# Moving the statistics and normalisations of the first token tiles to other substeps in a fused layer norm, linear attention and dense layer

**Profile.** The page is one execution under the profiler, slowest core; times in us unless marked ns, Lnnn a source line. Parts: engine busy times, 40 slices in busy tenths (PEclk is TensorE's granted clock), DMA queues, the critical chain, the costliest instruction groups (busy, mean ns, idle before and its releaser), DMA issues.

```text
span 1524.4 us, 29320 instructions; the slowest of 8 cores (1516.5 to 1524.4 us)
## 1 busy us (share of the span) xinstructions
PE 1451.2 (95%) x9117; PEld 671.0 (44%) x9296; DVE 750.4 (49%) x1283; ACT 947.2 (62%) x1721; POOL 63.9 (4%) x82
## 2 busy tenths in 40 slices
PE   4988899999999999889999999999999999999998
PEld 2444454555555555533444444444444444444443
DVE  4265666666666663365444434444443443444432
ACT  5264465656656665667666666666666667666781
POOL 3000000000000000000000000000000000000000
PEclk9999999999999999999999999999999999999999
DMA  9865485555545532422223313323331331333131
GB/s 194 208 172 156 143 200 161 169 162 178 162 152 178 165 133 98 84 77 91 76 97 118 118 56 111 118 71 103 112 122 50 118 118 65 109 111 104 43 111 70
DMA packets 71844, 186.17 MB, mean 122 GB/s; under 512 B 8432, under 2 KB 16624, under 8 KB 69904
## 3 DMA queue, kind: packets, MB, share of 16 engines
q1 hardware_dynamic: 43408, 108.09, 22.2%
q0 software_dynamic: 28288, 76.19, 18.5%
HBM read 142.95 MB, written 50.39 MB: 127 GB/s over the span
## 4 chain that ended last, share of the span: by engine, by line
PE 85%; DMA 5%; DVE 4%; issue 3%; ACT 1%; DVEq 0%; ACTq 0%; SPq 0%; POOLq 0%
PE ps L616 14%; PE ps L621 14%; PE ps L608 13%; PE ps L465 12%; PE ps L472 12%; PE ps L589 7%; PE ps L571 4%; PE ps L411 4%; PE ps L437 3%; DMA xtok<-x_rows 2%; DMA rows_scratch<-rr 1%; DVE stat L666 1%; DMA W<-wk 1%; DMA rb<-rows_scratch 1%; PE ps L524 1%
## 5 line engine op out<-in xcount | busy, mean ns | idle before, releaser
L923 ACT ACTIVATE kp<-ps 128x512 bf16<-128x512 f32 x512 | 269.9, 601 | 145.0 <-PE ps L411 144.9
L858 DVE TENSOR_TENSOR yflat<-ps,rb 64x512 bf16<-64x512 f32 x256 | 175.7, 686 | 265.6 <-ACT rb L1012 263.0
L1007 ACT ACTIVATE rb<-ps 64x512 f32<-64x512 f32 x256 | 151.8, 593 | 215.5 <-PE ps L589 215.0
L997 ACT ACTIVATE kp<-ps 128x512 bf16<-128x512 f32 x512 | 264.9, 605 | 7.3 <-PE ps L571 4.2
L472 PE MATMUL ps<-W,xn 128*128 128x512 bf16 x976 | 248.1, 379 | 14.1 <-DVE yflat L712 5.5
L465 PE MATMUL ps<-xn,W 128*128 128x512 bf16 x979 | 250.7, 386 | 9.4 <-DMA W<-wk 3.4
L621 PE MATMUL ps<-yflat,W 128*128 128x512 bf16 x995 | 258.1, 379 | 1.5 <-issue 0.6
L589 PE MATMUL ps<-kp,xtok 128*128 128x512 bf16 x510 | 193.2, 379 | 2.1 <-DVE yflat L858 0.7
L1012 ACT ACTIVATE rb<-rb 64x512 f32<-64x512 f32 x256 | 161.3, 630 | 39.6 <-ACT rb L1007 3.4
L878 DVE SCALAR_TENSOR_TENSOR ctxacc<-ps,bsum_sb,xb 128x512 f32<-128x512 f32 x128 | 96.1, 750 | 134.6 <-PE ps L621 131.2
L621 PEld LDWEIGHTS ps<-yflat,W 128*128 128x128 bf16 x1024 | 96.4, 98 | 129.6 <-issue 19.9
(11 more groups left out here) (61 smaller groups left out, 1122.6 us busy)
## 6 DMA issues: line engine op xcount, KB each, us to landing
xb<-xT POOLq DMA_DIRECT2D x16, 2048.0 KB, 14.4
outT<-ctxacc SPq DMA_DIRECT2D x128, 256.0 KB, 2.0
xtok<-x_rows SPq DMA_DIRECT2D x14, 2048.0 KB, 12.6
xb<-xT SPq DMA_DIRECT2D x28, 1024.0 KB, 17.6
xn_scratch<-xn POOLq DMA_DIRECT2D x32, 512.0 KB, 5.6
xn<-xn_scratch POOLq DMA_DIRECT2D x8, 1024.0 KB, 9.2
xflat<-xn_scratch POOLq DMA_DIRECT2D x8, 1024.0 KB, 9.1
rb<-rows_scratch SPq DMA_DIRECT2D x14, 512.0 KB, 6.2
```

Of the source, the lines that this page charges most:

```text
L858: ve.tensor_mul(yT[t % 2][sl, h // 2, :], NUM[H % 2][sl, :], rb[sl, 2 + (H // 2) % 2, :]).then_inc(v_y, 1)
L923: ac.activation(kp[n % 8][:], KF[n % 4][:], AF.Exp).then_inc(a_kp, 1)
L997: ac.activation(kp[m % 8][:], QF[m % 4][:], AF.Exp).then_inc(a_qp, 1)
L1007: ac.activation(rb[o:o + 64, (H // 2) % 2, :], NUM[H % 2][64 - o:128 - o, :], AF.Ln, bias=1e-6).then_inc(a_ln, 1)
```

**Timings so far.**

| what | value |
|---|---|
| time, median of 3 runs | 1526.56 us (1525.52 to 1527.47) |
| profiled execution, its time | 1525.95 us |
| its span on the slowest core | 1524.4 us |
| spans of the 8 cores | 1516.5 to 1524.4 us |
| PE busy | 1451.2 us, 95% |
| DVE busy | 750.4 us, 49% |
| ACT busy | 947.2 us, 62% |
| granted TensorE clock, mean of the core | 0.996 |

**Task.**

```python
xn = layernorm(x)                                   # no scale, no bias
q, k, v = [(xn @ W + b) per head] ; 16 heads of 64
q_prime, k_prime = exp(q @ wq_feat), exp(k @ wk_feat)   # 256 features
k_sum   = k_prime.sum(over tokens)
context = einsum('bnhf,bnhd->bhfd', k_prime, v)
attn    = einsum('bnhf,bhfd->bnhd', q_prime, context) / (q_prime . k_sum + 1e-6)
ffn     = xn @ W.T + b + (xn @ V_r) @ C.T
out     = x + attn @ Wproj + bproj + ffn
```

**Modification.** The eight statistics pieces of tile 2 are spread behind the V evictions 2 to 6 of tile 0 instead of 5 to 7, its moments come before the last V eviction, and its 1/std and mean row stand ahead of period 1 instead of at substep 1 of it. The statistics of tile 3 stand one by one at substeps 24 to 31 of period 1, instead of all eight in one block at substep 0 of period 2; its 1/std is taken at substep 0 and its mean row at substep 2 of period 2 (4 and 5 before). The normalisations of tiles 2, 3 and 4, one piece every second substep, start at substeps 8, 10 and 6 of periods 1, 2 and 3 instead of 14, 14 and 8. The statistics of tiles 4 and 5 keep their places (from substep 15 of period 2 and 7 of period 3).

```diff
             for g in range(8):
                 v_out(0, g)
-                for k in {5: (0, 1, 2), 6: (3, 4, 5), 7: (6, 7)}.get(g, ()):
+                for k in {2: (0,), 3: (1, 2), 4: (3, 4), 5: (5, 6), 6: (7,)}.get(g, ()):
                     stats(2, k)
-            moments(2)
+                if g == 6:
+                    moments(2)
+            mean_row(2)
             for s in range(1, NT):
 
-                a0 = {1: 14, 2: 14, 3: 8}.get(s, 0)
+                a0 = {1: 8, 2: 10, 3: 6}.get(s, 0)
                 for i in range(32):
-                    if s == 1 and i == 1:
-                        mean_row(2)
-                    if s == 2 and i == 0:
-                        for k in range(8):
-                            stats(3, k)
+                    if s == 1 and i >= 24:
+                        stats(3, i - 24)
+                    if s == 1 and i == 31:
                         moments(3)
-                    if s == 2 and i == 5:
+                    if s == 2 and i == 2:
                         mean_row(3)
...
-            late = {1: (2, 1), 2: (3, 4)}
+            inv_std(2)
+            late = {1: (NT, 0), 2: (3, 0)}
```

**Outcome.** The edit hardly moved the run time (-0.48%).

The changed kernel takes 1518.58 us (median of 4 runs, 1518.05 to 1519.05) against 1526.05 us of the kernel before (median of 4, 1525.52 to 1527.47): 7.5 us less, ratio 0.9952 with a 95% interval of 0.9939 to 0.9965. All times in this document are medians over the runs in which neither die of the chip lay behind at a lower granted clock, since that lengthens a run whatever the kernel.

The account below looks back on a forecast made before the run. TensorE was taken to bound nearly the whole kernel, but to wait in periods 1 to 3 for VectorE and ScalarE, held by the mean-row round trip. 3 + 1.4, about 4.4 us, gave 1522.2 us, range 1518.5 to 1526.3 us.

Parts of the forecast that it names:

- the sum of 4.4 us: Whole kernel: 3 us from period 3 starting sooner plus 1.4 us from one normalisation in period 3.
- 2 us would come back: Period 1: first exponentials no longer wait for 1/std of tile 2, behind most of a 3.2 us wait; 2 us back.
- The mean row of tile 2 would come 3 us sooner: Tile 2: mean row about 3 us sooner, broadcast near 80.5 instead of 83.7 us, VectorE waiting some 4 us at substep 8.
- The last V eviction of period 1 would come 3.5 us later than before: End of period 1: VectorE is the bound and pays tile 3's statistics (4.84 us) inside; last V eviction about 3.5 us later.
- the mean row of tile 3 2 us sooner: Period 2: the block at its head is gone, so the mean row of tile 3 comes some 2 us sooner.
- Period 3 would start 3 us sooner: Period 2: most of TensorE's 5.5 us wait for V evictions was there; period 3 expected to start 3 us sooner.
- One normalisation ahead of the statistics of tile 5: Period 3: one normalisation ahead of the 12.87 us wait for tile 5's token rows, worth 1.4 us where VectorE bounds afterwards.
- Later periods would keep the lead: After period 3: later periods run at TensorE's pace and keep the lead of about 4.4 us.
- The way to be slower: Periods 1 and 2: wait at substep 8 delays evictions, VectorE stays bound, 3.5 us never recovered: 1530 us; slower 0.09.

Follow-up runs that it names:

- the part for tile 2 alone: Kernel before, with only tile 2's statistics behind V evictions 2 to 6, moments before the last, 1/std and mean row ahead of period 1: 1521.40 us.

**Why the prediction was right, and which size was off.**

The main cause of the measured 7.5 us is that the statistics of tile 2 end sooner. Their mean row comes 3.3 us sooner (mean of the cores), which shortens two paths that run side by side: the rows and their broadcast, and the exponentials of period 1 with TensorE behind them. With the statistics, the 1/std and the mean row of tile 2 moved alone, the kernel took 1521.4 us beside 1525.7 us of the kernel before, 4.3 of the 7.5 us. The other some 3 us come from the statistics of tile 3 and the sooner starts of the normalisations together: with the starts of tiles 2 to 4 put back the changed kernel took 1522.7 us, with the statistics of tile 3 put back 1520.7 us. How much of the gain is waits and how much is TensorE's clock, which fell behind waits less often after the change, no run separates; an estimate from the granted clock puts the clock's part at 2.3 us at most.

- Faster was forecast, with 1522.2 us and a range of 1518.5 to 1526.3 us; measured were 1518.58 us, 0.08 us inside its lower end. The mechanism held, and the sum of 4.4 us was too small.
- The exponentials of period 1 would no longer wait for the 1/std of tile 2, and 2 us would come back. The wait of TensorE did fall from 3.2 to 0.8 us. But this was no gain of its own: with the 1/std moved behind the fourth exponential and the mean row left late, this wait fell to 1.3 us, the kernel took 1529.40 us beside 1529.45 us of the kernel before, and VectorE waited 3.15 to 5.41 us for the broadcast (0 to 2.62 us before). The prediction listed the 2 us beside the sooner mean row without asking which of the two ends last.
- The mean row of tile 2 would come 3 us sooner, its broadcast near 80.5 us, and VectorE would wait some 4 us for it at substep 8. This was right: 3.3 us sooner, the first normalisation at 79.7 us (mean of the cores), a wait of 2.6 to 4.4 us.
- The last V eviction of period 1 would come 3.5 us later than before, and the mean row of tile 3 2 us sooner. **This term was mis-sized.** Measured were 2.3 us later and 3.9 us sooner. VectorE had the same work from its first normalisation to that mean row in either order, 22.2 us after the change and 22.3 us before, so a start 3.8 us sooner came out whole at the mean row of tile 3. With the part for tile 2 alone, and the statistics of tile 3 still in a block at the head of period 2, that mean row came at 101.9 us too. The order does count where it leaves VectorE idle: with the normalisations started at substep 8 and the block left there, VectorE waited 1.69 us for TensorE at the end of period 1, and the mean row came at 104.8 us.
- Period 3 would start 3 us sooner. It started 5.4 us sooner (last V eviction of period 2, mean of the cores). To the 3.9 us the earlier start of the normalisations of tile 3 added 1.7 us, where 1 us was counted: they end at substep 24 instead of 28, and from there VectorE is no longer behind TensorE. With that start alone put back to 14, the stretch from the fourth to the last V eviction of period 2 took 9.74 us instead of 8.06. The clock isn't behind this stretch: near 125 us it had fallen to 0.50 on 5 of the 8 cores before the change and fell on none after, but with the statistics of tile 3 alone put back it fell there on 7 cores, and the stretch was still 8.16 us.
- One normalisation ahead of the statistics of tile 5 would be worth 1.4 us. Right: from the first to the fourth V eviction of period 3 it took 7.13 instead of 8.54 us, and with that start alone put back to 8 they took 8.54 us. The end of period 3 gave back 0.55 us of it, which was not counted. The largest wait of TensorE in the part changed, for a context sum that stands behind these statistics, was left as it was (4.1 us before, 4.0 after).
- Later periods would keep the lead: at the end of period 4 it is 6.3 us, in the whole spans 6.6 us by the mean of the cores. The last microsecond of the measured time, a smaller distance of the slowest core from the mean, was not forecast and its cause wasn't sought.
- The way to be slower, that VectorE stays the bound and period 1 is never made up, did not come. It has a grain of truth: with the statistics of tile 3 moved into period 1 but the normalisations left at substeps 14, 14 and 8, TensorE waited 5.8 us at the turn to period 2 for V evictions (2.2 us with the whole change), and the kernel took 1.3 us more than with the part for tile 2 alone.

**What to carry to other kernels.**

Where an in-order engine starts a round trip through memory that comes back to itself (statistics, rows out, broadcast, next rows), the moment at which the first link is issued sets the later ones; a link that was made 3.3 us sooner in the first period was worth 4.3 us here, as TensorE's wait beside it went too. A large wait in the list of waits can be worth nothing when a second chain ends beside it: free it alone and look at which wait takes its place. Work of one engine costs the same in any order as long as the engine never stands idle, so put it where the engine would wait (here the statistics of tile 3 fill 1.69 us at the end of a period), and end it before the next critical evictions begin. Two moves can be worth something only together, so put them back one by one.

**What the runs showed of the hardware.**

The wait for the exponentials held TensorE of the kernel before for more than its 3.2 us on most cores. Windows of core 1 of the kernel before, behind that wait (window, length, busy time of TensorE and instructions, then the other engines, granted clock, DMA share, GB/s):

```profile
74.00:75.00 1.00, 0.53 (x8) 0.36 (x8) 0.26 (x1) 0.38 (x2) 0.00 (x0) 1.00 0.15 4
...
76.00:77.00 1.00, 1.00 (x7) 0.52 (x6) 0.00 (x0) 1.00 (x3) 0.00 (x0) 0.50 0.00 0
77.00:78.00 1.00, 1.00 (x7) 0.52 (x6) 0.00 (x0) 0.01 (x1) 0.00 (x0) 0.50 0.00 0
```

The same core with the part for tile 2 alone, where that wait is 0.8 us:

```profile
74.00:76.00 2.00, 2.00 (x23) 1.11 (x22) 0.84 (x2) 1.14 (x3) 0.00 (x0) 1.00 0.53 98
76.00:78.00 2.00, 2.00 (x27) 1.23 (x27) 0.19 (x1) 1.59 (x4) 0.00 (x0) 1.00 1.08 309
```

The granted clock stood at 0.50, the 1.2 GHz level, about a microsecond after TensorE had resumed, and 7 matmuls were done in a microsecond where 23 to 27 were done in two at 1.00, the 2.4 GHz level. From the second to the third group of key features it was 4.35 us before and 2.86 us with the part for tile 2 alone (mean of the cores), so 1.5 us. The clock fell so on 7 of the 8 cores, after the same wait of 3.2 us; core 6 stayed at 1.00. Core 6 had no gain from that: its first normalisation came 27.1 us after its first V eviction, in the mean of the 8 cores it was 26.6 us, and it waited 2.62 us for the broadcast there, more than any other core. With the exponentials freed and the mean row left late the fall near 75 us was absent on all 8 cores, and the time was the same. The Trainium skill, "TensorE: Matmul & The Clock Gate", section "What's actually happening", says that the throttled state is the default and that activity releases it; the fall on 7 cores agrees with this, and core 6 shows that a wait of this length need not bring it.

The change did not remove such falls, it made them fewer. Near 85 us, behind the wait for a V eviction held by the broadcast, the clock fell on 6 of 8 cores after the change (on core 1 behind a wait of 2.05 us), and on none before; near 125 us it fell on 5 cores before and on none after. Over 60 to 250 us the mean granted clock was 0.96 to 0.99 on the cores before and 0.97 to 0.99 after, 0.969 and 0.981 in their mean. An estimate from these: 0.012 of 190 us is 2.3 us of full clock, the most that the clock can have to do with the 6.6 us, and less where TensorE was not what the others waited for.

The write of a tile's two rows, 4 KB, took 2.38 us in the chain after the change (core 1), 3.96 us in that of before (core 6):

```profile
73.40 3.96 DMA rows_scratch<-rr
```

For tile 2 it took 1.54 to 4.09 us over the cores after the change and 2.25 us in the mean, from issue to landing. The Trainium skill, "DMA: Bandwidth & Descriptors", section "Anatomy of one DMA", gives some 2 us as the part of a transfer that does not depend on its size; it is measured there for transfers issued by GpSimd. These, issued by SyncE, lie near it in the mean, and the shortest below it.
